# A decoder layer on one core: the prologue of the self-attention rebuilt around the first head group

## The chip, the cores and the metric

The kernel runs on one core of one Trainium2 chip. The metric is device time in microseconds (us), the median of several runs; the profile is one further execution of the same program. TensorE multiplies (weights are loaded ahead of each matmul, results go to PSUM, eight banks of 512 f32 columns), VectorE and ScalarE work elementwise on SBUF and PSUM, GpSimd on SBUF alone, and SyncE issues most DMAs. GpSimd issues some too.

## The reference, cut to what matters

One token sequence of 1024 rows with 128 features goes through three residual blocks, each behind a layer norm:

```
q = x @ W_q                                   # 16 heads of 8 features
latent = (x @ W_k + x @ W_v) @ W_down_kv
k, v = latent @ W_up_k, latent @ W_up_v
s = (q k^T / sqrt(128)) * exp(-0.01 |t - t'|) # per head, 1024 x 1024
x = x + (softmax(s) @ v) @ W_o
x = x + cross_attention(layernorm(x), ctx of 6404 rows, mask)
x = x + fp4_quantized_ffn(layernorm(x))
```

Everything is float32.

## The kernel before, in words

All five engines have their own program, written by hand in order; semaphores tie them together. Nothing is reordered by a scheduler.

**Prologue.** The inputs are loaded, and the 6404 context rows ("memory") go to `mem_front` and, further back, into a buffer that later holds attention outputs. After layer norm and a few products of weights, TensorE projects keys and queries, features on partitions and the 1024 tokens on columns, into PSUM banks 0 to 3. The decay is put into the operands: exp(-c|t - t'|) = exp(-ct) exp(ct') below the diagonal and the reverse above it, so there are *lower* and *upper* keys and queries: KL, QL, KU, QU, in the order KL, QL, QU, KU. For each, in two halves of 512 tokens, VectorE scales the projection with the exponential (`scale_operand`, L789), and the product is split into three bf16 parts: ScalarE copies the high part (L606), VectorE subtracts it (L802), ScalarE copies the middle part (L610), VectorE subtracts that and writes the low part (L806). The parts stand in `parts_sb`.

**Way into operand layout.** SyncE stores the parts of all heads into DRAM scratch (`k_scratch`, L328, and `q_scratch`, L333) and loads them back per head group (`load_operand`, L351; `load_first_queries`, L362): an operand of one group of 4 heads has 72 partitions of part and feature, loaded by three DMAs of 24 rows. There are two operand buffers, `ops[0]` for head group 0 and `ops[1]` for group 1, each with KL, QL, KU, QU. The rows above the 72 are cleared beforehand (`spare_rows`; for `ops[1]` by GpSimd, four memsets at L488, behind its five DMAs for the feed-forward weights).

**Row maxima.** For each head and tile of 128 queries a *maximum unit* finds the largest decayed score: two matmuls of 512 columns on TensorE (L986, with the lower operands), then one fused multiply and maximum on VectorE (L813). 16 units make a set (half the tokens of a head group); there are 128 units. After 16 of them TensorE transposes the maxima, VectorE splits them into three bf16 parts (L833 to L836), and SyncE writes these into three rows, the *shift rows*, of the query operands (`load_shift`, L393: three DMAs for QL, three for QU). Scores then come out with the maximum taken off.

**Pairs.** 32 pairs of key blocks follow, each with nine score units (TensorE L986, exponential on ScalarE L678, diagonal blocks merged by GpSimd) and the product with the values (L1095). Into the pairs, four maximum units are threaded. `MAX_LEAD` says how many units beyond the first 16 come ahead of pair 0. Between the first maximum units TensorE transposes the memory (`mem_tiles`, L1109) and takes the rounded part off in PSUM (`mem_rest`, L1116), and ScalarE writes the high and low part (L633, L638), from unit `MEM_UNIT` on. TensorE does not start pair 0 before the last low part (`s_mlo`), the upper operands and the shift rows of the first set are there:

```
if b == 0:
    pe.wait_ge(s_op[1][g % NB], 16 * 6 * (g // NB + 1))
pe.wait_ge(s_sh[hg % 2], 16 * 2 * PARTS * (hg // 2 + 1))
```

Cross-attention and feed-forward follow and are not changed.

Of the kernel before, what the change touches and what calls it, by code (L numbers as in the profile page):

```python
# [7 lines left out]
ALU = mybir.AluOpType  # L8
# [7 lines left out]
P = 128  # L16
# [17 lines left out]
def decoder_layer(nc, x, ctx, mask, w_q, w_k, w_v, w_o, w_down_kv, w_up_k, w_up_v,  # L34
# [29 lines left out]
    MAX_LEAD = 7  # L64
# [3 lines left out]
    MEM_UNIT = 8  # L68
# [10 lines left out]
    with ExitStack() as stack:  # L79
# [11 lines left out]
        ident = sb("ident", [P, P])  # L91
        wq_sb = sb("wq_sb", [P, D]); wo_sb = sb("wo_sb", [P, D])
# [20 lines left out]
        with ExitStack() as first_stack:  # L113
# [5 lines left out]
            sb0("pad_first", [P, NK * P - 4 * S + P - MEM_FRONT * D])  # L119
            parts_sb = sb0("operand_parts", [P, 4, PARTS, S], BF16)  # L120
# [29 lines left out]
        assert NRING * MP == NT * HEADS * VW  # L150

# [73 lines left out]
        scaled = [probs[:, 4, :], probs[:, 5, :]]  # L225
        wq_dh, wuk_dh = probs[:, 6, 0:D], probs[0:DL, 6, D:2 * D]
# [7 lines left out]
        s_wsum = sem("kv_weights_summed"); s_wl = sem("weights_laid_out")  # L234
# [4 lines left out]
        s_mid = sem("mid_ready"); s_lo = sem("lo_ready"); s_scr = [sem(f"scratch_written_{w}") for w in range(4)]  # L239
        s_op = [[sem(f"lower_operands_loaded_{b}") for b in range(NB)], [sem(f"upper_operands_loaded_{b}") for b in range(NB)]]  # L240
        s_scr0 = sem("first_half_written"); s_op0 = sem("first_half_operands_loaded"); s_mt = sem("memT_psum_ready"); s_mtc = sem("memT_psum_taken")
# [3 lines left out]
        s_mT = sem("maxT_ready"); s_sp = sem("shift_split"); s_sh = [sem("shift_loaded_0"), sem("shift_loaded_1")]  # L245
# [34 lines left out]
        def max_slot(mu):  # L280
            return (mu + max(mu - 1, 0) // UNITS) % 2

# [34 lines left out]
        def _(sp):  # L317
# [5 lines left out]
            def store_parts(w):  # L323
                if w in (KL, KU):
                    for part, ready in ((0, s_hi), (1, s_mid), (2, s_lo)):
                        sp.wait_ge(ready, NH * (turn_of(w) + 1))
                        for slot in range(part, SLOTS, PARTS):
                            sp.dma_start(k_scratch[w // 2, slot].rearrange("d h n -> (d h) n"),  # L328
                                         parts_sb[:, w, part, :]).then_inc(s_scr[w], 16)
                    return  # L330
                for half in range(NH):
                    sp.wait_ge(s_lo, NH * turn_of(w) + half + 1)
                    sp.dma_start(q_scratch[w // 2, half].rearrange("a d h n -> (d h) a n"),  # L333
# [3 lines left out]
            def load_operand(g, w):  # L337
                if g == 0:
                    sp.wait_ge(s_scr[w], 16 * (SLOTS if w in (KL, KU) else 1 if w == QL else NH))
# [1014 lines left out]
```

## Time and profile before

| what | us |
|---|---|
| median of three runs | 515.6 |
| lowest, highest | 515.0, 515.95 |
| the profiled execution's own time | 514.47 |
| its span | 512.6 |
| first score matmul | 31.18 |
| first maximum unit on VectorE | 32.34 |
| pair 0, first score matmul | 60.23 |

Times within the profile count from the start of the span. In the timeline a row is a run of equal instructions: start, duration, engine (a q behind it: its sequencer, which issues DMAs), line, what is written from what, how many, and in brackets the idle time ahead of them and what ended it. The chain of waits goes back from the last instruction of the program. A row of the windows view has, for one stretch, the busy time of each engine with its instructions, then the granted TensorE clock as a share of full speed, the mean busy share of the DMA engines and the rate in GB/s.

### The profile page before, as it was taken

The numbers are of one execution on the slowest core, as the hardware profiler recorded it, in microseconds if no ns is written. First come the engines' busy times: TensorE is split into PE (matmuls) and PEld (weight loads), VectorE is DVE, ScalarE is ACT, GpSimd is POOL, SyncE is SP. The second block draws the span as 40 slices with busy tenths as digits, with TensorE's granted clock in tenths as the row PEclk, the third lists the DMA queues.
The fourth block names the chain that finished last, engine by engine and source line by source line (L and its number), as shares of the span: only waits on it lengthen the run. The fifth ranks groups of instructions, "written<-read, shape, count | busy, mean of one in ns | idle before, by whom it ended". The sixth has DMA issues, their size and how long they took to land.

```text
span 512.6 us, 9426 instructions
## 1 busy us (share of the span) xinstructions
PE 476.9 (93%) x3224; PEld 314.6 (61%) x3224; DVE 357.8 (70%) x858; ACT 330.7 (65%) x659; POOL 227.8 (44%) x420
## 2 busy tenths in 40 slices
PE   7449898999999999997998999999999999999997
PEld 6205433333333333333446999999999999899995
DVE  6799988888888887851447346776666676764354
ACT  4645776778787877787767583837556473838521
POOL 6830156777886878666683423231322423210000
PEclk9858999999999999999999999999999999999999
DMA  8987310016002500003269834334351534310000
GB/s 237 300 283 152 75 23 4 1 45 145 2 2 60 127 5 2 2 2 124 69 174 311 258 95 129 119 96 126 99 164 58 165 94 121 103 45 1 6 6 6
DMA packets 27955, 49.19 MB, mean 96 GB/s; under 512 B 4140, under 2 KB 15860, under 8 KB 27332
## 3 DMA queue, kind: packets, MB, share of 16 engines
q1 hardware_dynamic: 27156, 47.87, 33.1%
q0 software_dynamic: 224, 0.54, 0.4%
q8 instruction: 26, 0.43, 0.3%
q10 hardware_dynamic: 528, 0.18, 0.2%
q14 instruction: 21, 0.17, 0.1%
HBM read 43.67 MB, written 4.72 MB: 94 GB/s over the span
## 4 chain that ended last, share of the span: by engine, by line
PE 72%; DVE 16%; ACT 8%; issue 3%; DMA 1%; POOL 1%; DVEq 0%; POOLq 0%; ACTq 0%
PE banks L986 49%; PE banks L1095 12%; DVE banks L813 8%; PE banks L1241 8%; ACT probs L678 4%; ACT logits L689 1%; DMA x_sb<-in_x 1%; DVE logits L889 1%; PE banks L1149 1%; DVE probs L802 1%; DVE operand_parts L806 1%; ACT operand_parts L610 0%; PE banks L1294 0%; ACT operand_parts L606 0%; DVE row_max L813 0%
## 5 line engine op out<-in xcount | busy, mean ns | idle before, releaser
L678 ACT ACTIVATE probs<-banks 128x512 f32<-128x512 f32 x288 | 155.8, 602 | 47.8 <-PE banks L986 45.0
L813 DVE CUSTOM_DVE_ANT_0 banks<-banks,decay 128x1024 f32<-128x1024 f32 x128 | 154.1, 1247 | 22.4 <-PE banks L986 22.3
L986 PE MATMUL banks<-operands 112*128 112x512 bf16 (+4 forms) x736 | 145.9, 331 | 22.3 <-DMA operands<-query_parts 12.9
L986 PEld LDWEIGHTS banks<-operands 115*128 115x128 bf16 (+1 forms) x736 | 56.7, 98 | 133.5 <-ACT probs L678 59.6
L986 PEld LDWEIGHTS banks<-mem,pT 128*128 128x128 f32 (+1 forms) x816 | 105.6, 191 | 7.8 <-ACT pT L699 0.2
L986 PE MATMUL banks<-mem,pT 128*128 128x128 f32 (+1 forms) x816 | 109.5, 276 | 0.0
L699 ACT ACTIVATE pT<-banks 128x512 f32<-128x512 f32 (+1 forms) x104 | 60.4, 580 | 54.5 <-PE banks L1241 54.5
L889 DVE CUSTOM_DVE_ANT_0 logits<-banks,mring 128x512 f32<-128x512 f32 (+1 forms) x85 | 56.0, 668 | 40.1 <-PE banks L986 29.0
L1095 PE MATMUL banks<-probs,v_ext 128*32 128x512 f32 x512 | 68.2, 604 | 1.3 <-ACT probs L678 0.5
L517 POOL TENSOR_TENSOR rstd<-mv,half_neg 128x1 f32<-128x1 f32 x16 | 8.8, 550 | 130.3 <-DVE mv L930 79.5
L530 POOL TENSOR_SCALAR mring<-mring 128x1024 f32<-128x1024 int32 (+1 forms) x46 | 43.9, 954 | 45.5 <-DMA mring<-in_mask_BxSxS_ik 43.5
L548 POOL TENSOR_TENSOR probs<-probs 128x128 f32<-128x128 f32 x128 | 58.4, 456 | 10.6
L1241 PE MATMUL banks<-ident,logits 128*128 128x128 f32 (+1 forms) x408 | 61.7, 273 | 0.0
L689 ACT ACTIVATE logits<-logits,neg_max 128x1024 f32<-128x1024 f32 (+1 forms) x56 | 58.7, 1049 | 0.0
L544 POOL TENSOR_SCALAR_AFFINE_SELECT probs<-probs 128x128 f32<-128x128 f32 x128 | 37.4, 292 | 34.4 <-ACT probs L678 29.9
L1241 PEld LDWEIGHTS banks<-ident,logits 128*128 128x128 f32 (+1 forms) x408 | 47.9, 140 | 4.0 <-issue 2.2
L986 PE MATMUL banks<-memT_hi,qc_hi 128*128 128x512 f32 (+1 forms) x104 | 49.3, 474 | 1.0 <-DVE cmax L889 0.9
L986 PE MATMUL banks<-memT_hi,qc_lo 128*128 128x512 f32 (+1 forms) x104 | 40.2, 386 | 0.0
L986 PE MATMUL banks<-memT_lo,qc_hi 128*128 128x512 f32 (+1 forms) x104 | 39.9, 384 | 0.0
L537 POOL TENSOR_SCALAR_AFFINE_SELECT probs<-probs 128x512 f32<-128x512 f32 x32 | 20.3, 635 | 39.8 <-ACT probs L678 38.2
L1095 PEld LDWEIGHTS banks<-probs,v_ext 128*32 128x32 f32 x512 | 10.4, 107 | 21.2 <-ACT probs L678 15.9
L986 PEld LDWEIGHTS banks<-memT_hi,qc_lo 128*128 128x128 f32 x104 | 19.5, 188 | 4.2
(168 smaller groups left out, 497.5 us busy)
## 6 DMA issues: line engine op xcount, KB each, us to landing
mring<-in_mask_BxSxS_ik SPq DMA_DIRECT2D x39, 512.0 KB, 3.6
operands<-key_parts SPq DMA_DIRECT2D x24, 192.0 KB
operands<-query_parts SPq DMA_DIRECT2D x21, 192.0 KB
key_parts<-operand_parts SPq DMA_DIRECT2D x10, 256.0 KB, 3.3
mem<-in_ctx SPq DMA_DIRECT2D x3, 832.0 KB, 9.1
mask<-in_mask_BxSxS_ik SPq DMA_DIRECT2D x9, 256.0 KB, 2.8
pT<-in_mask_BxSxS_ik SPq DMA_DIRECT2D x9, 256.0 KB, 3.1
query_parts<-operand_parts SPq DMA_DIRECT2D x4, 384.0 KB, 4.7
```

What stands on the lines that cost most here:

```text
L530: pool.tensor_scalar(src.bitcast(F32), src, -1.0, -NEG, ALU.add, ALU.mult).then_inc(s_ma, 1)
L537: pool.affine_select(out=upper, in_=upper, compare_op=ALU.is_ge, fill=0.0, base=-1, pattern=[[0, HG], [-1, P]], channel_multiplier=1).then ...
L544: link(pool.affine_select(out=diag, in_=diag, compare_op=ALU.is_ge, fill=0.0, base=0, pattern=[[1, P]], channel_multiplier=-1))
L548: pool.tensor_tensor(diag, diag, upper[:, h, :], ALU.add).then_inc(s_mg, 1)
L678: act.activation(probs[:, to, :], PS[:, u % 3, :], ACT.Exp).then_inc(s_p, 1)
L689: act.activation(y, y, ACT.Exp, bias=neg_max[:, t:t + 1], accum_out=esum[:, t, e:e + 1]).then_inc(s_e, 1)
L699: last = act.activation(pT[:, n % 3, 0:o], PS[:, 2 + n % 2, 0:o], ACT.Copy)
L813: dve.tensor_tensor_reduce(out=rows, in0=rows, in1=decay[:, off:off + S], scale=1.0, scalar=-3.0e38, op0=ALU.mult, op1=ALU.max, accum_out= ...
L889: dve.tensor_tensor_reduce(out=logits_sb(t)[:, k0:k0 + kw], in0=PS[:, logits_bank(n), 0:kw], in1=mk, scale=1.0, scalar=-3.0e38, op0=ALU.ad ...
L986: return pe.matmul(o, a, b, start=start, stop=stop, skip_group_check=alone)
L1095: last = pe.matmul(PS[h * VW:(h + 1) * VW, 3, :], v_ext[:, kt, g * HG + h, :], probs[:, (gb % 2) * HG + i, :], start=(b % NT == 0), stop=( ...
L1241: last = pe.transpose(PS[0:kw, 2 + n % 2, j * P:(j + 1) * P], logits_sb(t)[:, k * P:k * P + kw], ident[:, :])
```

## The change

- The weights keep their natural order; the two copies on ScalarE that permuted them are gone, and the stores put the heads in order instead.
- `parts_sb` moves into `ops[1]`, operand buffer 2. GpSimd's clears of that buffer and its feed-forward weight DMAs wait for all stores.
- The parts of head group 0 of the lower operands are stored first and alone, part by part, then loaded; the other heads follow after the upper operands.
- The lower split is reordered. The upper operands are scaled in place in PSUM; ScalarE copies their parts from there, and TensorE subtracts each part in PSUM with a bf16 negative identity (`upper_remainder`), two matmuls behind each of the first four maximum units.
- `MAX_LEAD` goes from 7 to 5, `MEM_UNIT` from 8 to 6, and the first two pairs get a fifth maximum unit.
- The first shift rows of QU go out on GpSimd's queue, the others stay on SyncE's.

```
-    MAX_LEAD = 7
+    MAX_LEAD = 5
+    MORE_MAXIMA = 2
-    MEM_UNIT = 8
+    MEM_UNIT = 6
...
-            parts_sb = sb0("operand_parts", [P, 4, PARTS, S], BF16)
+        parts_sb = ops[1][:, :, :, :].rearrange("p w h n -> p (w h n)")[:, 0:4 * PARTS * S].rearrange(
+            "p (w a n) -> p w a n", w=4, a=PARTS)
...
+            def store_key(w, slot, h0, h1, done):
+                sp.dma_start(k_scratch[w // 2, slot, :, h0:h1, :].rearrange("d h n -> h d n"),
+                             parts_sb[h0 * HD:h1 * HD, w, slot % PARTS, :]).then_inc(done, 16)
+            def store_query(w, half, part, h0, h1, done):
+                sp.dma_start(q_scratch[w // 2, half, part, :, h0:h1, :].rearrange("d h n -> h d n"),
+                             parts_sb[h0 * HD:h1 * HD, w, part, half * BANK:(half + 1) * BANK]).then_inc(done, 16)
...
-                for w in (QL, QU):
+                for w in (QL,) if hg == 0 else (QL, QU):
...
-            store_parts(KL)
-            store_parts(QL)
+            sp.wait_ge(s_hi, NH)
+            store_key(KL, 0, 0, HG, s_k0)
+            store_key(KL, 3, 0, HG, s_k0)
...
             load_operand(0, KL)
             load_first_queries(0)
+            sp.wait_ge(s_lo, 2 * NH)
+            for part in range(PARTS):
+                store_query(QL, 1, part, 0, HEADS, s_scr[QL])
             load_first_queries(1)
-            store_parts(QU)
-            store_parts(KU)
+            sp.wait_ge(s_ulo, NH)
+            for half in range(NH):
+                for part in range(PARTS):
+                    store_query(QU, half, part, 0, HEADS, s_scr[QU])
+            sp.wait_ge(s_ulo, 2 * NH)
+            for slot in range(SLOTS):
+                store_key(KU, slot, 0, HEADS, s_scr[KU])
+            for slot in range(SLOTS):
+                store_key(KL, slot, HG, HEADS, s_scr[KL])
+            for part in range(PARTS):
+                store_query(QL, 0, part, HG, HEADS, s_scr[QL])
             load_operand(0, QU)
...
+            pool.wait_ge(s_k0, 16 * SLOTS)
+            pool.wait_ge(s_scr0, 16 * PARTS)
+            for w in range(4):
+                pool.wait_ge(s_scr[w], 16 * (SLOTS if w in (KL, KU) else NH * PARTS))
+            for w, value in ((KL, ONES_PAIR), (QL, 0.0), (QU, 0.0), (KU, ONES_PAIR)):
+                pool.memset(spare_rows(1, w), value).then_inc(s_spare[1], 1)
+            pool.wait_ge(s_spare[1], 4)
             pool.dma_start(wd_raw[:, :], w_down).then_inc(s_fw, 16)
...
+            pool.wait_ge(s_sp, 1)
+            for i in range(PARTS):
+                row = queries(0, QU, 0)[SHIFT_ROW + i:SHIFT_ROW + i + 1, :, :]
+                pool.dma_start(row.rearrange("p h (t q) -> p (h t) q", q=P), shift_parts[:, i, :]).then_inc(s_shq, 16)
...
-            act.wait_ge(s_wk, 16 * 5)
-            act.wait_ge(s_w, 16 * 4)
-            for dst, src in ((wuk_dh, wuk_sb), (wq_dh, wq_sb)):
+            act.activation(ident_nb[:, :], ident[:, :], ACT.Copy, scale=-1.0).then_inc(s_idc, 1)
...
+            for piece in (high, middle, low):
+                for w in (QU, KU):
+                    for half in range(NH):
+                        piece(w, half)
...
+                    if hg == 0:
+                        pe.wait_ge(s_shq, 16 * PARTS)
+                    pe.wait_ge(s_sh[hg % 2], shift_loads(hg))
...
+            def upper_remainder(k):
+                part, w, half = k // 4, (QU, KU)[k // 2 % 2], k % 2
+                pe.wait_ge((s_hi, s_mid)[part], 2 * NH + k % 4 + 1)
+                pe.matmul(PS[:, (2 if w == QU else 0) + half, :], ident_nb[:, :], parts_sb[:, w, part, half * BANK:(half + 1) * BANK],
+                          start=False, stop=True, skip_group_check=True).then_inc(s_rps, 1)
...
                 max_late(mu)
+                if mu < 4:
+                    upper_remainder(2 * mu)
+                    upper_remainder(2 * mu + 1)
```

On SyncE's queue, from the first query loads to the first shift rows, before (`operand_parts` is `parts_sb`; each row has the shape of the DRAM or operand side):

```order
L362 DMA operands<-query_parts 24x2048 x6
L333 DMA query_parts<-operand_parts 128x3x512 x2
L328 DMA key_parts<-operand_parts 128x1024 x5
L351 DMA operands<-query_parts 24x2x2048 x3
L351 DMA operands<-key_parts 24x4096 x6
L351 DMA operands<-query_parts 24x2x2048 x3
L393 DMA operands<-shift_parts 1x16x128 x6
```

The same stretch now:

```order
L363 DMA operands<-query_parts 24x2048 x3
L333 DMA query_parts<-operands 16x8x512 x6
L329 DMA key_parts<-operands 16x8x1024 x5
L329 DMA key_parts<-operands 12x8x1024 x5
L333 DMA query_parts<-operands 12x8x512 x3
L352 DMA operands<-query_parts 24x2x2048 x3
L352 DMA operands<-key_parts 24x4096 x6
L352 DMA operands<-query_parts 24x2x2048 x3
L394 DMA operands<-shift_parts 1x16x128 x3
```

Seven stores stood here and now 19 do, among them those of the other twelve heads; of the six `key_parts` loads the last three, and the `query_parts` loads behind them, fill operand buffer 2 and stand ahead of the shift rows, as they did before.

On GpSimd, from the clear of a weight rest to the first pair, before:

```order
L476 MEMSET wg_raw 32x2x128
L477 DMA wd_raw<-in_L_ffn_w_down 128x352
L480 DMA wg_raw<-in_L_ffn_w_gate 128x2x128
L482 DMA wg_raw<-in_L_ffn_w_gate 96x128
L480 DMA wg_raw<-in_L_ffn_w_up 128x2x128
L482 DMA wg_raw<-in_L_ffn_w_up 96x128
L488 MEMSET operands 64x2048 x4
L537 AFFINE_SELECT probs<-probs 128x512
```

And now:

```order
L501 MEMSET wg_raw 32x2x128
L507 MEMSET operands 64x2048 x4
L510 DMA wd_raw<-in_L_ffn_w_down 128x352
L513 DMA wg_raw<-in_L_ffn_w_gate 128x2x128
L515 DMA wg_raw<-in_L_ffn_w_gate 96x128
L513 DMA wg_raw<-in_L_ffn_w_up 128x2x128
L515 DMA wg_raw<-in_L_ffn_w_up 96x128
L520 DMA operands<-shift_parts 1x16x128 x3
L568 AFFINE_SELECT probs<-probs 128x512
```

The four clears of buffer 2 moved ahead of the weight DMAs, and three shift DMAs came in behind these.

On TensorE, the first maximum units (two matmuls of 512 columns each), before:

```order
L1023 MATMUL banks<-ident,xw_sb 128x128
L986 MATMUL banks<-operands 128x512 x18
L1109 MATMUL banks<-ident,mem_front 128x128 x4
L986 MATMUL banks<-operands 128x512 x2
L1109 MATMUL banks<-ident,mem_front 128x128 x4
```

And now:

```order
L1082 MATMUL banks<-ident,xw_sb 128x128
L1045 MATMUL banks<-operands 128x512 x2
L1164 MATMUL banks<-operands,ident_nb 128x512 x2
L1045 MATMUL banks<-operands 128x512 x2
L1164 MATMUL banks<-operands,ident_nb 128x512 x2
L1045 MATMUL banks<-operands 128x512 x2
L1164 MATMUL banks<-operands,ident_nb 128x512 x2
L1045 MATMUL banks<-operands 128x512 x2
L1164 MATMUL banks<-operands,ident_nb 128x512 x2
L1045 MATMUL banks<-operands 128x512 x6
L1177 MATMUL banks<-ident,mem_front 128x128 x4
```

Eight matmuls came in among the first four units, and the memory's transposes start behind the seventh unit instead of the ninth.

## Rows read from the trace of the kernel before

**Rows 1.** The page, first line.
```profile
span 512.6 us, 9426 instructions
```
**Rows 2.** Chain of waits, 0 to 64 us: start, duration, engine, what, line.
```profile
12.71 1.97 PE banks L986 x4
...
30.98 1.27 DVE operand_parts L806 x2
...
32.34 1.23 DVE banks L813
```
**Rows 3.** Timeline of TensorE, 31 to 44 us.
```profile
31.18 1.87 PE L986 MATMUL banks<-operands 112*128 112x512 bf16 x4 [12.90 <-DMA operands<-query_parts]
```
**Rows 4.** Timeline of VectorE, units 16 and 30 and one weight scale group.
```profile
51.83 1.26 DVE L813 CUSTOM_DVE_ANT_0 banks<-banks,decay 128x1024 f32<-128x1024 f32 x1
...
67.67 0.55 DVE L822 TENSOR_REDUCE turnT<-wg_raw 128x24 f32<-128x384 f32 x1
...
68.89 1.22 DVE L813 CUSTOM_DVE_ANT_0 banks<-banks,decay 128x1024 f32<-128x1024 f32 x1
...
71.21 1.26 DVE L813 CUSTOM_DVE_ANT_0 banks<-banks,decay 128x1024 f32<-128x1024 f32 x1
```
**Rows 5.** Timeline of TensorE, 60 to 86 us: the first matmuls of pair 0.
```profile
60.23 4.50 PE L986 MATMUL banks<-operands 112*128 112x512 bf16 x19 [0.55 <-ACT memT_lo L638]
```
**Rows 6.** Timeline of SyncE's queue: the first shift rows.
```profile
54.19 3.78 SPq L393 DMA_DIRECT2D operands<-shift_parts  x6
```
**Rows 7.** DMA issues, 0 to 70 us: count, size each, median us to landing.
```profile
operands<-shift_parts SPq DMA_DIRECT2D x6, 4.0 KB, 1.7
...
wd_raw<-in_L_ffn_w_down POOLq DMA_DIRECT2D x1, 176.0 KB, 3.7
```
**Rows 8.** Timeline of all engines, 0 to 45 us: TensorE's last projection, the split.
```profile
13.93 1.47 DVE L789 SCALAR_TENSOR_TENSOR probs<-banks,probs 128x512 f32<-128x512 f32 x2 [2.01 <-PE banks L986]
...
18.00 0.27 PE L1023 MATMUL banks<-ident,xw_sb 128*128 128x128 f32 x1
...
18.81 1.23 ACT L606 ACTIVATE operand_parts<-probs 128x512 bf16<-128x512 f32 x2 [1.36 <-DVE probs L789]
19.47 1.29 DVE L802 TENSOR_TENSOR probs<-probs,operand_parts 128x512 f32<-128x512 f32 x2
...
20.86 1.29 DVE L806 TENSOR_TENSOR operand_parts<-probs,operand_parts 128x512 bf16<-128x512 f32 x2
```
**Rows 9.** DMA issues, 0 to 20 us: the lower key stores.
```profile
key_parts<-operand_parts SPq DMA_DIRECT2D x5, 256.0 KB, 2.5
```
**Rows 10.** Windows: stores, three stretches of loads, pair 1.
```profile
18.00:20.00 2.00, 0.28 (x3) 0.04 (x1) 1.90 (x4) 1.19 (x2) 1.68 (x4) 1.00 1.02 381
26.00:28.00 2.00, 0.00 (x0) 0.00 (x0) 1.91 (x4) 1.76 (x5) 2.00 (x2) 0.50 0.79 199
40.00:42.00 2.00, 1.80 (x6) 0.58 (x5) 2.00 (x4) 0.00 (x0) 0.00 (x0) 0.50 0.75 156
...
60.23:65.60 5.37, 5.02 (x27) 1.55 (x27) 5.37 (x9) 4.30 (x8) 2.84 (x7) 1.00 0.79 180
65.60:72.10 6.50, 6.04 (x44) 2.16 (x40) 5.88 (x13) 4.90 (x10) 3.58 (x9) 1.00 0.03 5
```
**Rows 11.** Windows of 0.25 us around the two changes of the granted clock.
```profile
22.75:23.00 0.25, 0.00 (x0) 0.00 (x0) 0.25 (x1) 0.00 (x0) 0.00 (x0) 0.56 0.80 258
...
43.25:43.50 0.25, 0.25 (x4) 0.16 (x3) 0.07 (x2) 0.23 (x1) 0.00 (x0) 0.98 0.57 131
```
**Rows 12.** Timeline of GpSimd: weight DMAs and the clears of buffer 2.
```profile
18.42 0.80 POOL L477 DMA_DIRECT2D wd_raw<-in_L_ffn_w_down  x1 [0.31 <-POOL wg_raw L476]
...
21.23 0.55 POOL L482 DMA_DIRECT2D wg_raw<-in_L_ffn_w_up  x1
...
23.28 7.04 POOL L488 MEMSET operands<- 64x2048 f32 x4 [1.51 <-DVE decay L796]
```
**Rows 13.** DMA issues, 30 to 50 us: the upper key stores.
```profile
key_parts<-operand_parts SPq DMA_DIRECT2D x5, 256.0 KB, 4.4
```

More of the change, by code:

```diff
@@ L281, in max_slot, with shift_loads @@
             return (mu + max(mu - 1, 0) // UNITS) % 2
+        def shift_loads(hg):
+            return 16 * PARTS * (2 * (hg // 2 + 1) - (1 - hg % 2))
         def rows_slot(hg):
@@ L321, in _ @@
             sp.dma_start(xb_sb[:, :], xb.rearrange("(p a) -> p a", a=1)).then_inc(s_w, 16)
[L323 to L333, printed above, removed]
-                                 parts_sb[:, w, :, half * BANK:(half + 1) * BANK]).then_inc(
-                                     s_scr0 if w == QL and half == 0 else s_scr[w], 16)
+            def store_key(w, slot, h0, h1, done):
[4 more added lines that the diff above has]
+                             parts_sb[h0 * HD:h1 * HD, w, part, half * BANK:(half + 1) * BANK]).then_inc(done, 16)
             def load_operand(g, w):
-                if g == 0:
-                    sp.wait_ge(s_scr[w], 16 * (SLOTS if w in (KL, KU) else 1 if w == QL else NH))
+                if g == 0 and w == KL:
+                    sp.wait_ge(s_k0, 16 * SLOTS)
+                elif g == 0 or g == 1 and w in (KL, QL):
+                    sp.wait_ge(s_scr[w], 16 * (SLOTS if w in (KL, KU) else NH * PARTS))
                 if g < NB:
@@ L628, in mem_high @@
                 act.wait_ge(s_mt, c + 1)
-                if c == 0:
-                    act.wait_ge(s_scr0, 16)
-                    for w in range(4):
-                        act.wait_ge(s_scr[w], 16 * (SLOTS if w in (KL, KU) else 1 if w == QL else NH))
                 act.activation(memT_hi[:, k0:k0 + kw], PS[:, c % 4, 0:kw], ACT.Copy).then_inc(s_mhi, 1)
@@ new lines, in low @@
+            def low(w, half):
+                cols = slice(half * BANK, (half + 1) * BANK)
+                dve.wait_ge(s_mid, NH * turn_of(w) + half + 1)
+                dve.tensor_tensor(parts_sb[:, w, 2, cols], scaled[turn_of(w)][half], parts_sb[:, w, 1, cols],
+                                  ALU.subtract).then_inc(s_lo, 1)
+            dve.wait_ge(s_tab, 2)
+            scale_operand(KL, 0)
+            scale_operand(KL, 1)
+            scale_operand(QL, 0)
+            remainder(KL, 0)
@@ L808, in max_unit @@
+            remainder(KL, 1)
+            remainder(QL, 0)
+            low(KL, 0)
+            low(KL, 1)
+            low(QL, 0)
+            scale_operand(QL, 1)
+            dve.wait_ge(s_iota, 2)
+            dve.tensor_scalar(decay[:, :], iota_d[:, :], 0.0, None, ALU.min).then_inc(s_iota2, 1)
+            remainder(QL, 1)
+            scale_operand(QU, 0)
+            low(QL, 1)
+            scale_operand(QU, 1)
+            scale_operand(KU, 0)
+            scale_operand(KU, 1)
             def max_unit(mu):
@@ L1228, in _ @@
                 early(n, 7)
+                if n < MORE_MAXIMA:
+                    max_turn(mu + 4)
                 pv(2 * n)
```

114 lines of the change are left out of this document (61 added, 53 removed).

## The prediction

> **What bounds the kernel now.** The page gives the span, 512.6 us [rows 1]; the profiled run's own time is 514.47, so 1.9 us lie outside the span, and the median of the three timed runs, 515.6, is 1.1 us above that run. I make the sum on the profiled run and add the difference to 515.6. About 0.2%, 1.0 us, is what a measurement of this kernel can tell from no change.
>
> Next I read the chain of waits over the first 64 us, because the diff ends there [rows 2]. Until 12.71 it is loading, layer norm and weight products. Then it is the split: VectorE's last split step ends at 32.25 and the first maximum unit starts at 32.34, with no gap. The timeline of TensorE shows a second bound right beside it: its first score matmul starts at 31.18 after 12.90 us of waiting for a load of query parts [rows 3]. So an earlier load alone or a shorter split alone would gain about 1 us; both have to move, and the change moves both. From 32.34 on, the timeline shows one maximum unit after another on VectorE, 1.18 us apart (51.83 for unit 16, 71.21 for unit 30, with the split of the maxima and one group of weight scales between) [rows 4]. Pair 0 starts at 60.23, held for 0.55 by the last low part of the memory [rows 5]. The shift rows were no bound: six DMAs from 54.19 took 3.78 to issue, the last went out near 57.4, and such a DMA lands 1.7 after its issue [rows 6, 7], so at 59.1. From pair 3 on, the change touches nothing, and all that follows moves with the start of pair 2.
>
> **The change part by part.** Together at nothing: the two copies for a permuted weight layout (what used them waited for a later ScalarE step), the bf16 copy of the negative identity (ScalarE waits for TensorE right behind it), the exponential of the decay table behind the lower split (due only when the first operands have landed), ScalarE's former wait for all stores ahead of the memory (there it waited for TensorE). If ScalarE were full there, each would cost its own 0.3 to 1.8 us.
>
> Lower split. A scaling step takes 0.7 (two in 1.47), a subtraction 0.65 (two in 1.29), a ScalarE part 0.62 (two in 1.23) [rows 8]. The new order treats three pieces first (both halves of the lower keys, half of the lower queries). The second projection ends at 14.68 [rows 2], the third, estimated from the two, 0.9 later, so the third scaling ends at 16.3, and six subtractions of 0.65 end at 20.2; ScalarE's 0.62 steps fit between. Before, the same query part ended at 21.5. VectorE's remaining steps (four scalings, two subtractions, the clamp of the decay table, some waits: 4 x 0.7 + 2 x 0.65 and about 1.8 for the rest) end near 26.
>
> First stores and loads. The last key store now goes out at 19.5; in the first 20 us a key store landed 2.5 after its issue [rows 9], so at 22.0. Then come 0.885 MB of loads (three DMAs of 24 x 8 KB, three of 24 x 4 KB). Loads of 24 rows ran at 199, 156 and 180 GB/s in three stretches [rows 10]: 4.4 to 5.7 us, of which I take 4.9 by the 180, the row with two such operands and nothing else; with 1.7 for issue and landing the first matmul starts at 28.6 (27.9 to 29.8), against 31.18. That is 2.6 us gained. VectorE is free by then.
>
> Four slow rounds. TensorE stands idle from 18.3 [rows 8]; the granted clock fell at 22.75, to the lower level of 1.2 GHz, and was back at 43.25, when TensorE had stood without a gap for some 2 us [rows 11]. So the first rounds run at the lower level, four matmuls in 1.87 [rows 3]; at the higher one 19 took 4.50, four 0.95 [rows 5]. Each of the first four maximum units now brings two 512-column matmuls more for the upper remainders, so a round takes 1.87 instead of VectorE's 1.18: 2.7 us lost over four rounds if the clock stays low, nothing if it is high. With no gap it should rise on the way; I take 1.6. Unit 16 then starts at 28.6 + 1.0 + 16 x 1.18 + 1.6 = 50.1, against 51.83: 1.7 earlier. Starting the memory tiles two units earlier costs nothing at the higher clock (VectorE kept its 1.18 beside them).
>
> Shorter lead. Two units fewer ahead of pair 0: 2.4 us. Pair 0 **could** start at 60.23 - 1.7 - 2.4 = 56.1.
>
> What pair 0 now waits for. The parts lie in operand buffer 2, so everything that fills that buffer has to wait for all stores. The upper low parts come out of the third and fourth slow round; the queries' are done at 28.6 + 3 x 1.87 + 0.6, some 34.6 with a rise of the clock on the way. Only then does SyncE issue its remaining 19 stores, 3.37 MB (six of 128 KB, five of 256, five of 192, three of 96). Stores of 2 KB rows ran at 381 GB/s [rows 10]: 8.8 us, with 1.7 for issue and landing until 45.1. (At the loads' 156 GB/s the 1.28 MB of the 12-head stores alone would need 8.2 instead of 3.4: until 49.9; the row of stores is nearer.) GpSimd's four clears, hidden before at 23 to 30, wait for that: 7.2 us [rows 12], until 52.3. On SyncE the loads of the second buffer's lower keys and queries wait for the clears, and the first shift DMAs are queued behind them. Six loads of 192 KB, 1.18 MB, at 180 GB/s are 6.6, with 1.7 until 60.6; the feed-forward weights, moved behind the clears, put 0.53 MB into the same time (1.4 us at 381, half of it counted): 61.3, and the shift rows behind that, 61.5. That DMAs queue up so is in the trace: a key store issued behind operand loads landed after 4.4 us instead of 2.5 [rows 9, 13]. On GpSimd the five weight DMAs take 3.4 us to issue (18.42 to 21.78) [rows 12], and three shift DMAs follow, by the nearest rows 0.55 to 0.80 each, the last landing 1.7 to 3.7 after its issue [rows 7, 12]: 58.5 to 61. Both roads end near each other, and pair 0 starts at **61.5** instead of 56.1 (59.5 with 199 GB/s and stores 1 us sooner, 64 with 156 GB/s and all of the weights counted): 1.3 us later than before.
>
> The Trainium skill (DMA: Bandwidth & Descriptors, section "Why a DMA increments its semaphore by 16 and not by 1") says that a DMA uses the largest number of engines, at most 16, that divides the slowest dimension of both sides. Loads of 24 rows would have 12 engines, with which the DMA share of 0.75 in the load stretch agrees [rows 10]. By it the new 12-head stores, which no run here shows, would have 12 as well, 1.28 MB would need 4.5 us instead of 3.4, and the sum below would be 518.3.
>
> Two more units in pairs 0 and 1. In pair 0 VectorE has finished its backlog while waiting, so it costs nothing. In pair 1 VectorE has five units and a group of weight scales (68.89 - 67.67 = 1.22), 7.1 us, against the 6.5 us of pair 1 before [rows 4, 10]: 0 to 0.9, I take 0.3.
>
> Sum: pair 2 starts 1.3 + 0.3 = 1.6 us later; the profiled run 514.5 + 1.6 = 516.1, the median **517.2**.
>
> **The rivals.** (A) *The clock falls ahead of pair 0.* TensorE's next unit is issued near 56.5, and then it idles until 61.5, 5 us; before, the clock fell 4.5 us after the last matmul [rows 11]. Pair 0 holds 5.02 us of TensorE work [rows 10]; if the clock is down for the first 2.5 to 5 us of the pair (an estimate from its one return at 43.25), 1.2 to 2.5 are lost. About 1.8 more: 519.0. Against it: the idle time is just above that one example.
>
> (B) *The shift is in time and VectorE's row of maxima decides* (not slower). Up to the end of unit 30 VectorE needed 72.4 - 32.3 = 40.1 us; its work alone is 31 x 1.18 + 1.1 + 1.2 = 38.9. From 29.6 with the 1.6 lost in the slow rounds it ends at 70.1 to 70.7: 2.0 us gained, 513.6. It decides if the shift has landed by 56, that is if the stores are down 5 us sooner than in my sum, at 40. For it: the shift rows are 4 KB each, and a lone one lands after 1.7. Against it: the 7.2 us of clears are certain.
>
> (C) *The shift does not wait for the loads' data*, only for their issue: the loads are issued 52.3 to 54.7, three shift DMAs of 0.63 each [rows 6] to 56.6, landing 57.7; GpSimd's road ends between 58.5 and 61. Pair 0 near 59.2: 514.5 + (59.2 - 60.23) + 0.3, and 1.1 for the median, 514.9. Against it stand the 4.4 us.
>
> (D) *The 12-head stores run at the loads' rate*: 4.8 more, 522.
>
> **How the numbers follow.** My forecast 0.36 (516.3 to 518.5), A 0.23 (518 to 520.5), B 0.15, C 0.19 (514.2 to 515.6), D 0.07. Faster by over 0.2%: B and half of C, 0.24. Within: the rest of C and the lowest part of the forecast, 0.19. Slower: 0.57. The range runs from 513.2, inside B, to 520.2, inside A; D and the ends are left out.
>
> **What would show it.** Right: the first maximum matmul near 28.6; granted clock 0.5 there; rounds of 1.9 us in the first units; GpSimd's clears from 45 to 52; pair 0 near 61.5, released by a DMA of shift parts, with VectorE idle ahead of it. Wrong: pair 0 released by the last low part of the memory or by VectorE (B); clears that start by 40; a first matmul after 30; no lost time in the first four rounds; a granted clock of 0.5 inside pair 0 (A).

## The result and the profile after

| | before | changed | ratio, 95% interval |
|---|---|---|---|
| time, median | 515.78 us (515.0 to 516.07, 4 runs) | 529.6 us (527.53 to 530.4, 4 runs) | 1.026 [1.0243, 1.0277] |
| profiled run / its span | 514.47 / 512.6 us [rows 1] | 529.33 / 527.3 us | |

The change makes the kernel 13.8 us slower, not the 1.6 us of the forecast; the profiled runs stand 14.9 us apart. The chain of waits of the changed kernel (start, duration, engine, what, line), the part that answers to [rows 2]:

```profile
19.89 2.66 DMA key_parts<-operands
...
24.56 4.91 DMA operands<-query_parts
...
48.92 2.43 DMA query_parts<-operands
...
51.63 7.13 POOL operands L507 x4
59.07 0.82 POOL wd_raw L510
...
62.46 0.97 POOL operands L520 x2
63.43 8.68 DMA operands<-shift_parts
72.20 5.86 PE banks L1045 x19
```

The first score matmul of pair 0 starts at 72.20. In the kernel before it started at 60.66: the row at 60.23 [rows 5] begins with the two matmuls of the maximum unit that opens pair 0 (112x512; a score has 115x128), and in the changed kernel that unit ran at 57.53, ahead of the wait. So pair 0 comes 11.5 us later. Read backwards: its shift rows (issued on GpSimd from 62.46, landed 8.68 after the last issue), ahead of them the feed-forward weights, ahead of them the clears, ahead of them the last store of the parts. SyncE's queue shows the stores and its own road to the shift:

```profile
35.70 3.76 SPq L333 DMA_DIRECT2D query_parts<-operands  x6
39.50 7.80 SPq L329 DMA_DIRECT2D key_parts<-operands  x10
47.35 2.32 SPq L333 DMA_DIRECT2D query_parts<-operands  x3
49.78 1.30 SPq L352 DMA_DIRECT2D operands<-query_parts  x3
51.19 8.74 SPq L352 DMA_DIRECT2D operands<-key_parts  x6
60.03 1.14 SPq L352 DMA_DIRECT2D operands<-query_parts  x3
61.21 2.13 SPq L394 DMA_DIRECT2D operands<-shift_parts  x3
```

Nineteen stores take 13.9 us to issue, 0.52 to 0.81 each and one 1.33, with no gap. The shift rows [rows 6] went out from 54.19 before; now from 61.21, with 1.18 MB of loads (six of 192 KB) queued between the clears and them. The waits (engine, line, what for: us in total, times, longest) and the windows (as [rows 10]) show who stood still:

```profile
PE banks L1045 <- DMA operands<-shift_parts: 14.1, 1, 14.1
DVE banks L870 <- PE banks L1045: 21.6, 6, 14.3
```
```profile
29.50:34.50 5.00, 4.80 (x12) 1.81 (x13) 2.92 (x5) 2.17 (x4) 0.00 (x0) 0.50 0.26 69
56.00:62.00 6.00, 1.31 (x5) 0.43 (x5) 3.75 (x8) 0.39 (x1) 5.68 (x7) 0.81 0.50 118
62.00:72.00 10.00, 0.00 (x0) 0.00 (x0) 0.00 (x0) 0.00 (x0) 1.92 (x4) 0.50 0.82 177
72.20:79.80 7.60, 7.60 (x33) 2.86 (x34) 5.06 (x8) 4.73 (x9) 3.60 (x9) 0.70 0.39 83
79.80:87.00 7.20, 6.42 (x45) 2.15 (x43) 7.05 (x14) 4.75 (x10) 3.63 (x9) 1.00 0.00 0
```

From 62 to 72 no compute engine but GpSimd has work; the DMA engines are busy (share 0.82, 177 GB/s). The granted clock, the column ahead of the DMA share, falls to 0.50 while TensorE waits, and pair 0 begins at that level: nineteen matmuls take 5.86 instead of 4.50 [rows 5]; both groups are eight matmuls of maximum units and eleven of scores. VectorE's timeline, against [rows 2, 4]:

```profile
30.87 1.23 DVE L870 CUSTOM_DVE_ANT_0 banks<-banks,decay 128x1024 f32<-128x1024 f32 x1 [5.74 <-PE banks L1045]
32.46 1.23 DVE L870 CUSTOM_DVE_ANT_0 banks<-banks,decay 128x1024 f32<-128x1024 f32 x1 [0.30 <-PE banks L1045]
...
51.21 1.27 DVE L870 CUSTOM_DVE_ANT_0 banks<-banks,decay 128x1024 f32<-128x1024 f32 x1
...
74.10 1.23 DVE L870 CUSTOM_DVE_ANT_0 banks<-banks,decay 128x1024 f32<-128x1024 f32 x1 [14.35 <-PE banks L1045]
...
83.40 1.23 DVE L870 CUSTOM_DVE_ANT_0 banks<-banks,decay 128x1024 f32<-128x1024 f32 x1
```

The first maximum is 1.5 us earlier than before, unit 16 only 0.6, and unit 28 (83.40 against 68.89 [rows 4]) 14.5 later. So nearly all of the loss has arisen by the end of pair 1.

### The profile page after: what moved, and what is told of

Its sections match the earlier page's. It is cut to its first block, busy times and chain, and to the rows that moved or that the text cites. A ratio compares the mean times of both kernels' runs of the same rounds, so it can differ in the third digit from the quotient of the medians.

```text
span 527.3 us, 9447 instructions
## 1 busy us (share of the span) xinstructions
PE 478.5 (91%) x3232; PEld 316.1 (60%) x3232; DVE 352.9 (67%) x850; ACT 331.6 (63%) x662; POOL 230.2 (44%) x423
## 4 chain that ended last, share of the span: by engine, by line
PE 69%; DVE 9%; ACT 7%; POOL 4%; DMA 4%; issue 3%; SPq 3%; DVEq 0%; POOLq 0%; ACTq 0%
PE banks L1045 48%; PE banks L1156 11%; PE banks L1314 8%; ACT probs L721 4%; DVE banks L870 3%; DMA operands<-shift_parts 2%; SPq L329 2%; POOL operands L507 1%; SPq L333 1%; ACT logits L732 1%; DMA operands<-query_parts 1%; DVE logits L948 1%; PE banks L1217 1%; DMA key_parts<-operands 1%; PE banks L1367 0%
## 5 line engine op out<-in xcount | busy, mean ns | idle before, releaser
L1045 PE MATMUL banks<-operands 115*128 115x512 bf16 (+4 forms) x736 | 145.2, 331 | 34.8 <-DMA operands<-shift_parts 14.1
L575 POOL TENSOR_SCALAR_AFFINE_SELECT probs<-probs 128x128 f32<-128x128 f32 x128 | 37.7, 295 | 34.6 <-ACT probs L721 30.1
```

What stands on the lines that cost most here:

```text
L575: link(pool.affine_select(out=diag, in_=diag, compare_op=ALU.is_ge, fill=0.0, base=0, pattern=[[1, P]], channel_multiplier=-1))
L1045: return pe.matmul(o, a, b, start=start, stop=stop, skip_group_check=alone)
```

## Experiments

All times are medians. Each group of runs stands beside runs of the kernel before on the same chip, whose medians were 515.24 (runs 1 to 4), 515.64 (5 to 8) and 515.95 (9 to 12); the ratio compares with these (that of the changed kernel with 515.78). Pair 0 starts with its first score matmul, here read from the single records of the trace. Its nineteen matmuls are always eight of maximum units and eleven of scores; in the kernel before and in runs 6 and 11 two of the eight, those of the opening unit, run directly ahead of that start (from 60.23, 60.76 and 59.76) and are counted in.

| run | pair 0 starts | its 19 matmuls | time, us | ratio to before |
|---|---|---|---|---|
| kernel before | 60.66 | 4.50 | 515.78 | |
| changed kernel | 72.20 | 5.86 | 529.6 | 1.026 [1.0243, 1.0277] |
| 1 shift first | 59.45 | 5.91 | 518.08 | 1.0052 [1.0031, 1.0072] |
| 2 other stores early | 68.62 | 5.87 | 526.31 | 1.0215 [1.0196, 1.0234] |
| 3 weights early | 69.57 | 5.49 | 527.3 | 1.0235 [1.0212, 1.0259] |
| 4 flat stores | 69.75 | 5.86 | 527.21 | 1.0225 [1.0204, 1.0246] |
| 5 warm, 88 | 71.89 | 5.97 | 529.39 | 1.0265 [1.0246, 1.0285] |
| 6 shift first, old lead | 61.19 | 4.50 | 519.14 | 1.0067 [1.0046, 1.0088] |
| 7 three moves | 63.26 | 5.61 | 519.72 | 1.0078 [1.006, 1.0097] |
| 8 three moves, no cast | 58.36 | 6.44 | 516.11 | 1.0 [0.9986, 1.0015] |
| 9 warm, 125 | 71.19 | 4.21 | 526.66 | 1.0212 [1.0191, 1.0233] |
| 10 as 8, warm | 59.38 | 4.52 | 515.08 | 0.9992 [0.9974, 1.001] |
| 11 as 8, old lead | 60.19 | 4.50 | 515.32 | 0.9986 [0.9977, 0.9996] |
| 12 own buffer | 59.63 | 5.31 | 515.71 | 0.9988 [0.997, 1.0006] |

**Theory:** pair 0 was late through the order of two queues. Everything that fills buffer 2 waits for all stores, and the shift rows stand behind it. **Rivals:** the DMA engines' rate would have made the shift late in any order; or the loss is TensorE's clock and the longer pairs, not the shift.

**Run 1.**

```diff
-            load_operand(1, KL)
-            load_operand(1, QL)
             load_shift(0)
+            load_operand(1, KL)
+            load_operand(1, QL)
             load_operand(1, QU)
...
-            pool.wait_ge(s_sp, 1)
-            for i in range(PARTS):
...
-                for w in (QL,) if hg == 0 else (QL, QU):
+                for w in (QL, QU):
```

> Edit to the changed kernel: SyncE issues all six shift DMAs of the first head group (the three of the upper queries included, which GpSimd issued) ahead of the loads of the second operand buffer; nothing else moves. Theory (the order of the queue): pair 0 was held only because the shift stood behind clears, loads and feed-forward weights. The shift split is done near 53.7, six issues of 0.63 to 0.70 us end near 57.9, and they land 1.7 to 2.5 later: pair 0 near 60 instead of 72.2, no fall of the clock ahead of it, time 529.6 - 12.2 - 1.4 = 516 (515 to 517.5). Rival 1 (the engines, not the order): the loads of the first buffer's upper operands and the weights fill the DMA engines, the shift lands near 66 all the same: 523. Rival 2 (the five-unit pairs and the slow rounds cost the time): pair 0 starts near 60 but VectorE's row of maxima holds pairs 0 and 1, and the end gains less than half: over 522.

Pair 0 starts 12.75 us sooner, the time falls by 11.5: the order is the main cause, and the rival of the engines' rate falls. The time lies 0.6 above the expected range: 2.8 us over the kernel before remain, though pair 0 starts 1.2 sooner than there. Two things show: the nineteen matmuls still take 5.91, and VectorE waits in pair 1, in its timeline, for weights that land late since the change moved them behind the clears:

```profile
59.45 5.91 PE L1038 MATMUL banks<-operands 115*128 115x128 bf16 x19 [1.54 <-DMA operands<-shift_parts]
```
```profile
70.45 0.55 DVE L874 TENSOR_REDUCE turnT<-wg_raw 128x24 f32<-128x384 f32 x1 [0.84 <-DMA wg_raw<-in_L_ffn_w_up]
```

**Runs 2 to 4** take the parts of the road to the shift apart, one at a time.

```diff
             load_first_queries(1)
+            for slot in range(SLOTS):
+                store_key(KL, slot, HG, HEADS, s_scr[KL])
+            for part in range(PARTS):
+                store_query(QL, 0, part, HG, HEADS, s_scr[QL])
             sp.wait_ge(s_ulo, NH)
```

> Edit to the changed kernel: the eight stores of the other twelve heads' lower keys and queries (five and three) are issued ahead of SyncE's wait for the upper low parts, in the stretch from 27 to 35.7 in which SyncE waited; the order of all else stays. Theory (SyncE's issue time is the length of the store row): 8 x 0.70 = 5.6 us leave the row that ended at 51.4, so it ends near 45.8, GpSimd's clears begin there, and pair 0 starts near 66.6 instead of 72.2: 524 (523 to 525). Rival 1 (the early stores take engines from the first loads): the first score matmul slips from 29.7 to 31 or later, and a quarter or more of the gain is lost: 525.5 or more. Rival 2 (the row of stores is not what the shift waits for): pair 0 stays at 72, 529.6.

3.3 us, not 5.6. SyncE's free stretch was shorter than I had read it: the load of the first queries' other half holds the queue until 31.43, and three of the eight stores went out only from 35.50, about when the wait was over in the changed kernel (35.70). The clears begin at 48.60 instead of 51.63, pair 0 3.6 sooner; the first score matmul does not slip (29.53). The row of stores is on the path.

```diff
+            pool.dma_start(wd_raw[:, :], w_down).then_inc(s_fw, 16)
...
             pool.wait_ge(s_k0, 16 * SLOTS)
...
-            pool.dma_start(wd_raw[:, :], w_down).then_inc(s_fw, 16)
```

> Edit to the changed kernel: the five feed-forward weight DMAs stand ahead of GpSimd's wait for the stores again, as in the kernel before (issued near 18 to 22); clears and shift DMAs stay behind. Theory (what lies between the clears' end at 58.8 and the shift at 72.1 is data: 1.18 MB of loads and 0.53 MB of weights on the same engines): 0.53 of 1.71 MB less, of 13.3 us some 3 to 4 go, pair 0 near 68.5, time 526 (525 to 527). Rival 1 (the loads alone decide, the weights ran in gaps): under 1 us, 529. Rival 2 (the weights now share the engines with the first stores and the first score matmul slips by 1 us or more): 527.5 to 529.

Both the theory and rival 2 came true. The weights now delay the first score matmul (31.11 instead of 29.70). But from the end of the clears (59.41) to pair 0 it is 10.2 us instead of 13.4: the weights cost 3.2 us there. The time, 527.3, lies between the two ranges.

```diff
+                sp.dma_start(k_scratch[w // 2, slot].rearrange("d h n -> (d h) n"),
+                             parts_sb[:, w, slot % PARTS, :]).then_inc(s_scr[w], 16)
```

> Edit to the changed kernel: the fourteen stores of all sixteen heads (three lower query parts, six upper query parts, five upper keys) write the same bytes to the same scratch area as 128 rows one after another, without the swap of head and dimension in the address, so heads and dimensions are exchanged in what is read back and the values are others; sizes, order and waits stay. Theory (the length of the store row is SyncE's issue, and the swapped address makes an issue 0.60 to 0.75 us instead of 0.32 to 0.46): eleven stores after 35.7 save 0.3 each, 3.3 us, the row ends near 48, time 526 (525 to 527). Rival (the row is as long as its data takes on the DMA engines): issues are shorter or not, but the last store lands at 51 all the same, time 529 to 530.

With the address of 128 plain rows the same six and five stores are issued in 0.46 and 0.51 us each instead of 0.63 and 0.64 (3.76 us for the six, 3.2 for the first five of the ten above; the next lines are SyncE's queue of this run):

```profile
35.05 2.78 SPq L341 DMA_DIRECT2D query_parts<-operands  x6
37.88 2.54 SPq L337 DMA_DIRECT2D key_parts<-operands  x5
40.46 3.97 SPq L329 DMA_DIRECT2D key_parts<-operands  x5
```

The clears start 2.6 us sooner (49.01), the time falls by 2.4, to 527.21, just above the expected range. Of the 2.6, 1.6 come from these eleven issues, 0.65 from an earlier start (35.05) and 0.5 from the twelve-head stores, whose address did not change, less 0.2 of a slower last landing. The last store lands at 48.7 instead of 51.4, so the rival falls as it was put. This run alone does not part issue from data, since the plain rows also move faster (333 GB/s from 37.85 to 40.45, against 248 from 39.50 to 42.70 in the changed kernel). The changed kernel's own queue does: an issue took 0.60 while the DMA engines had a share of 0.51 (35.70 to 39.50) and 0.61 at 0.85 (39.50 to 42.70), and the last store landed 2.43 after its issue, the first of the row 2.28. So the row of stores was paced by issue, and the swapped address is what made an issue of these stores long.

**Runs 5 and 9** price the clock.

```diff
             pe.wait_ge(s_mlo, NC)
+            keep_warm(125)
```

> Edit to the changed kernel: TensorE works through 88 transposes of the identity (four took 0.60 us at the higher clock) between its last maximum unit ahead of pair 0 and pair 0, that is in the 14 us in which it waits for the shift rows; nothing else changes, and the transposes write a bank that nothing reads before it is overwritten. This prices the fall of the clock ahead of pair 0 alone. If the clock costs what its windows say: pair 0 starts at 72.2 as before, its first nineteen matmuls take 4.5 instead of 5.86, the time is 528.2 (1.4 less; 527.7 to 528.6). If the loss behind the start of pair 0 is the five-unit pairs and not the clock: 529.3 to 529.9. If the transposes end after the shift has landed: 530 or more.

> Edit to the changed kernel: as the run with the 88 transposes, but 125 of them. The 88 ran at 0.112 us each and ended at 67.15; then TensorE stood idle for 4.3 us and the granted clock fell again at 69.9, so that run could not price the fall. 125 end near 71.3, less than 1 us ahead of the shift. If the clock is the loss inside pair 0: the first nineteen matmuls take 4.5 instead of 5.86 and 5.97, the time is 528.0 (527.3 to 528.6). If pairs 0 and 1 are held by something else (their five maximum units on VectorE): 529.3 or more.

The 88 said nothing: they ended 4.7 us ahead of pair 0, and the clock fell once more in the gap. With 125 TensorE's timeline reads:

```profile
56.59 13.86 PE L1050 MATMUL banks<-ident 128*128 128x128 f32 x125 [0.48 <-ACT memT_lo L681]
70.29 0.60 PE L1045 MATMUL banks<-operands 112*128 112x512 bf16 x2
71.19 4.21 PE L1045 MATMUL banks<-operands 115*128 115x128 bf16 x19 [0.30 <-DMA operands<-shift_parts]
```

4.21 instead of 5.86 for the same nineteen, with the granted clock at 1.00 from 56 to 75: 1.65 us are the clock. The time falls by 2.9, more than expected; 1.0 of it is a shift that landed earlier in the profiled run.

**Runs 6 to 8.** Run 6 is run 1 with `MAX_LEAD = 7`, `MEM_UNIT = 8`, `MORE_MAXIMA = 0`.

> Edit to the run with the shift first (518.1): the lead of the maxima, the start of the memory tiles and the four units a pair as in the kernel before (7, 8, 0 instead of 5, 6, 2). Question: why is that run 2.8 us slower than the kernel before, with pair 0 0.8 us earlier. Theory: with the shorter lead TensorE runs out of memory tiles and of units ahead of pair 0, the clock falls (0.69 in 56 to 59.4) and the first nineteen matmuls take 5.91 instead of 4.50; with the old lead TensorE is fuller, pair 0 starts near 60 at the higher clock, and the time is 515.5 to 516.5, since 1 us or so stays for VectorE's wait for the feed-forward weights (they landed at 70.4). Rival: that wait, and not the clock, is the loss; VectorE reaches the weight scales earlier and waits the longer: 517.5 to 518.5. Second rival: the old lead has no part in it, the pairs run as before: 518.

The first rival came nearest, with a time 0.6 above its range. The clock stays up (4.50), but VectorE reaches the weight scales sooner and waits 2.43 us for the weights instead of 0.84; the time is no better. This run also has a cast of 1.86 us in the split of the first maxima, against 0.98 in run 1, of which more below.

Run 7 joins runs 1 and 2 and issues the weights after the first maximum's matmuls. Runs 2 and 3 had shown a cast of 2.88 and 5.62 us on VectorE in the split of the first maxima, where 0.3 is usual.

```diff
+            pool.wait_ge(s_mx, 1)
             pool.dma_start(wd_raw[:, :], w_down).then_inc(s_fw, 16)
```

> Edit to the changed kernel, three moves together: the eight stores of the other heads' lower parts ahead of the wait for the upper low parts; all six shift DMAs on SyncE ahead of the second buffer's loads; the feed-forward weights issued when the first maximum unit's matmuls are done (near 31). The last store lands near 48.5, so GpSimd's clears run from 48.6 to 55.6 and lie over the split of the first maxima (52.2 to 53.7). In the run with the early stores the cast in that split took 2.88 us and ended 0.08 after the last clear, in the run with the early weights 5.62 us and ended 0.07 after the last clear, against 0.3 us elsewhere. If a clear keeps the cast from starting: the cast ends again with a clear, up to 55.7, the six shift DMAs are issued by 59.6 and land near 61.2, pair 0 near 61, 517 to 518.5. If those long casts had another cause: pair 0 at 58.3, 514 to 515.5.

Run 8 is run 7 with one line more:

```diff
-                link(dve.tensor_copy(shift_parts[:, 1, :], shift_r[:, 0, :]))
+                link(dve.scalar_tensor_tensor(shift_parts[:, 1, :], src, -1.0, shift_parts[:, 0, :], ALU.mult, ALU.subtract))
```

> Edit to the run with the three moves together: the cast from the remainder to the second shift part is written as the same subtraction from PSUM that makes the remainder, with a bf16 output (0.28 us by the row of that operation), so VectorE has no cast there; the values are the same. If the clears hold back a cast and not this form: the split takes 1.3 us and ends near 53, six shift DMAs are issued by 57 and land near 58.4, pair 0 at 58.4, and the time is 2 to 3 us below the run with the cast: 514.5 (513.5 to 515.5). If the clears hold back any operation of VectorE on those rows, or the long casts had another cause: no difference to the run with the cast.

GpSimd's clears and VectorE's cast in run 7, then the same place in run 8:

```profile
50.79 7.05 POOL L515 MEMSET operands<- 64x2048 f32 x4 [15.82 <-DMA key_parts<-operands]
```
```profile
53.25 4.66 DVE L888 CAST shift_parts<-shift_r 16x128 bf16<-16x128 f32 x1
```
```profile
52.36 0.28 DVE L888 SCALAR_TENSOR_TENSOR shift_parts<-banks,shift_parts 16x128 bf16<-16x128 f32 x1
```

The cast ends at 57.91, the last clear at 57.84; the other form takes 0.28 under the like clears of run 8 (50.53 to 57.58). Pair 0 comes 4.9 us and the end 3.6 us sooner, more than expected. A clear on GpSimd holds back a cast on VectorE: shown. Both times lie above their ranges, run 7 by 1.2 and run 8 by 0.6.

**Runs 10 and 11.** Run 8 now equals the kernel before. Pair 0 starts there at 58.36, 2.3 us sooner than before, but its nineteen matmuls take 6.44. Run 10 puts transposes into TensorE's idle time ahead of pair 0, run 11 takes back the lead.

```diff
+                if mu > UNITS + 1:
+                    pe.wait_ge(s_mlo, 10)
+                    keep_warm(5, 1)
             pe.wait_ge(s_mlo, NC)
+            keep_warm(12, 1)
```

> Edit to the run with the three moves and without the cast (516.1): TensorE works through five transposes of the identity after each of the last three maximum units ahead of pair 0 and twelve more ahead of pair 0 (27 x 0.112 = 3.0 us, laid into the idle time between 54 and 58.4); nothing else changes. In that run the clock fell at 57.3 with TensorE half idle from 54 on, and the first nineteen matmuls of pair 0 took 6.44 instead of 4.50. If the fall is what is left between that run and the kernel before: pair 0 at 58.4 at the higher clock, 1.5 to 2 us less: 514.3 (513.5 to 514.8). If it is the five-unit pairs: 516. If transposes run over the shift's landing: 516 to 517.

> Edit to the run with the three moves and without the cast (516.1): lead of the maxima, start of the memory tiles and units a pair as in the kernel before (7, 8, 0). If the shorter lead gains nothing once the shift is in time, since what it gives is lost to the clock: pair 0 starts near 59.7 at the higher clock (the shift landed at 58.2, VectorE is at unit 22), and the time is the kernel before less the 1.6 us by which the first maximum started sooner and the 0.5 by which pair 0 does: 514.3 (513.5 to 515). If the shorter lead is a gain of 2.4 us even so: 517 to 518.5.

In run 10 the last maximum unit ahead of pair 0 and the pair's first matmuls run at the higher clock in one group:

```profile
58.94 4.95 PE L1039 MATMUL banks<-operands 112*128 112x512 bf16 x21
```

Both end at the same time within their spread (515.08 and 515.32), each a little above its first range: with the shift in time and the clock up, no gain of the shorter lead shows. Pair 0 starts 0.8 us sooner in run 10, and the chain of waits of both runs goes through VectorE's maxima in pairs 0 and 1. But in run 10 the last transposes stand in that chain too, for 2.0 us (57.10 to 59.10), and VectorE waits 0.87 for the unit behind them; what the shorter lead would give with the clock up and without that wait, no run shows. Run 11 beats the kernel before by 0.14% (0.04 to 0.23), and the changed kernel by 14.3 us.

**Run 12** puts the parts back into a buffer of their own, as before; ScalarE's first high part of the memory then waits for the stores, chunk by chunk.

```diff
+            sb0("pad_first", [P, NK * P - 4 * S + P - MEM_FRONT * D])
+            parts_sb = sb0("operand_parts", [P, 4, PARTS, S], BF16)
...
-            pool.wait_ge(s_k0, 16 * SLOTS)
...
+                if c % PARTS == 0 and w < 4:
...
+                    act.wait_ge(s_scr[w], 16 * (SLOTS if w in (KL, KU) else NH * PARTS))
```

> Edit to the changed kernel: the parts lie in a buffer of their own again, over the place of the high half of the memory, whose chunks on ScalarE each wait for the stores of the parts that lie there; the clears of the second operand buffer are done early, as in the kernel before, and wait for nothing; feed-forward weights when the first maximum's matmuls are done; the eight other lower stores ahead of the wait for the upper low parts; the three shift DMAs on SyncE ahead of the second buffer's loads, the other three on GpSimd. If the cost of the change was the second buffer as the place of the parts: no clear lies over the split of the maxima, the shift is split at 53, its DMAs issued by 55 on two queues, landed by 57, pair 0 near 57, and the time is 512.5 to 515, the upper end if the clock falls ahead of pair 0 as in the run without the cast. If ScalarE's waits for the stores now hold the memory tiles: pair 0 waits for the last low part of the memory, 515 to 518.

No gain over run 11, and none over the kernel before that the interval shows. The shift was split at 53.7 and issued by 55, but its last rows landed at 59.5 beside the loads, which no longer wait for any clear; the clock fell at 60.07, just inside pair 0. The time lies in the range of the second case, but not for its reason: pair 0 waited for the shift rows (1.66 us), not for the memory. With the queues in order, the place of the parts costs nothing that these runs can tell.

## Why the prediction was wrong

Right in kind, by its own list: the first maximum matmul at the lower clock; slow rounds (the first five units stand 1.59, 1.71, 1.70 and 1.15 apart, 1.4 us over 4 x 1.18; forecast 1.6); clears of 7.1 us behind the last store; pair 0 released by a DMA of shift parts with VectorE idle. The times on that list were all too early: 29.70 instead of 28.6, the clears from 51.63 instead of 45, and pair 0 at 72.20 instead of 61.5. And one of its signs of being wrong came true, a granted clock of 0.50 inside pair 0: rival A, the fall of the clock, came **on top of** the forecast; the two were no alternatives. B and C fell: the shift was not in time, and it did wait for the data queued ahead of it. D fell as well: the twelve-head stores moved 259 GB/s, not the loads' 156.

The road was right. What failed are the sizes on it:

- **"8.8 us, with 1.7 for issue and landing until 45.1"** is the step that failed first. The row of stores was costed by data, at 381 GB/s. It is 13.2 us from the first issue (35.70) to the last (48.92), then 2.4 to land, at 51.4. The start was also 1.1 later than the 34.6 taken, the same 1.1 by which the first maximum matmul came late. Together 6.3 us. The price per issue stood in the trace for plain rows only: five stores took 2.71 us on SyncE's queue (the line below), 0.54 each, and nineteen at that price are 10.3, already above 8.8. The swapped address and the twelve-head stores (0.75 and more) make the rest.
- **"Six loads ... 6.6, with 1.7 until 60.6; the feed-forward weights ... 61.3"**, 9.2 us from the clears' end to the shift, was 13.4: 4.2 us more. The weights cost 3.2 there (run 3), not 0.7; the loads the rest. In these 13.4 us the changed kernel's DMA engines moved 2.3 MB (169 GB/s from 58.8 to 63.5, 175 from there to 72.2), and only 1.7 MB of loads and weights stood ahead of the shift rows. By this difference, an estimate, some 0.6 MB of the loads that SyncE issued behind them, from 63.39, moved before the last one landed; no run takes these loads away, so what they cost stays open.
- **The clears**, 7.2, were 7.4 with their start: 0.2 more.
- **The clock inside pair 0**: 1.65 us (run 9), in the forecast's sum nothing.
- **Pairs 0 and 1, "I take 0.3"**: from the first score matmul to unit 28 it was 8.23 us before (60.66 to 68.89), 9.55 with the clock kept (run 9: 71.19 to 80.74), so the first two pairs, with one more unit each, took 1.3 longer. The forecast set its 61.5, a shift that has landed, against 60.23, where the opening unit starts and not the first score; by that mark, which is 0.4 too early, they took 0.9 longer.

By the forecast's mark the errors add up: 6.3 + 4.2 + 0.2 + 1.65 + 0.6 = 12.95 of the 13.3 us between 14.9 and 1.6 in the profiled runs. The line of SyncE's queue in the kernel before that prices an issue of a plain store:

```profile
16.08 2.71 SPq L328 DMA_DIRECT2D key_parts<-operand_parts  x5
```

The gain that the change did have, 1.5 us at the first maximum, is 0.6 at unit 16 after the slow rounds, and run 11 shows about that at the end. On the rule of the Trainium skill that I weighed (DMA: Bandwidth & Descriptors, "Why a DMA increments its semaphore by 16 and not by 1"): the twelve-head stores would have 12 of 16 engines. Behind the landing of the last sixteen-head store (46.49) the DMA share was 0.74, near 12 of 16, against 0.84 with sixteen heads, so the trace agrees. But at these 259 GB/s (with sixteen heads 239) the 1.28 MB of the twelve-head stores are 4.9 us, and SyncE took 6.9 to issue them (42.75 to 49.67): the queue's issue set the pace, not the number of engines.

```profile
39.50:42.50 3.00, 2.78 (x16) 1.75 (x17) 3.00 (x6) 1.83 (x4) 0.00 (x0) 1.00 0.84 239
46.50:49.70 3.20, 3.20 (x20) 2.02 (x19) 3.20 (x7) 2.93 (x6) 0.00 (x0) 1.00 0.74 259
```

## What to carry to other kernels

When a change gives a buffer a second use, list everything that the new wait puts behind it on every queue, and multiply the number of DMAs by the issue time as well as the bytes by the rate: the larger of the two is the row's length. A small transfer that the next stage waits for goes ahead of bulk loads in the same queue; here that alone was 11.5 us. A wait on the path can have a second price: here TensorE's granted clock fell to 0.50 in it, and the next stage's first nineteen matmuls took 5.86 instead of 4.21 us.

## What the runs showed of the hardware that I had not expected

- A cast on VectorE (16 x 128, SBUF to SBUF) waits while GpSimd clears an SBUF buffer. In runs 2, 3 and 7 it took 2.88, 5.62 and 4.66 us and ended 0.07 to 0.08 after the last of four clears. In the changed kernel and in runs 1 and 6 it took 0.50, 0.98 and 1.86 and ended as close behind an earlier clear of the four: it got in between two of them. In the kernel before, with no clear over it, it took 0.21. The Trainium skill (SBUF — State Buffer, "Who interferes with whom") has a cast among the operations that may take the port pair that VectorE shares with GpSimd, and says that the one issued second blocks for the whole of the other's instruction; the trace agrees, and here the cast even stayed behind several clears in a row. An operation that reads PSUM took 0.28 in its place (run 8), and so did the subtraction from SBUF to SBUF right behind it, under the same clear (52.67 to 52.95).
- A store whose DRAM address swaps two dimensions took SyncE 0.63 to 0.64 us to issue, the same bytes as 128 plain rows 0.46 to 0.51 (run 4).
- The clock can fall without a long gap: in run 8 it fell near 57.3, behind idle times of TensorE of 0.58 and 0.55 us (54.82 and 56.12); the 1.10 ahead of pair 0 came only then, and nineteen matmuls took 6.44 instead of 4.50. In run 11 TensorE stood idle for 0.58, 0.28 and 0.54 us in the same place, and the clock stayed up. What makes the difference these runs do not show.
